# Graph attention with residual and normalisation: s and d computed first by a thin product, projection and V's tables in one stage behind it

## The diff under test

The first stage computes only s and d: the 8 columns of W a are the weights, turned x moves as 512 columns, and the result (8 rows) is copied to SBUF, stored for the rows of s, and turned back into PSUM. All sixteen groups of turned x stay in SBUF. Six units of masks are made in this stage. The second stage projects x again from there onto the 256 columns of W, VectorE multiplies both tables straight from PSUM, GpSimd only copies the two columns of exponentials, and the parts go through three staging buffers. Ten more units of masks are made with it. ScalarE unpacks these sixteen units as a plain copy. V's first eleven groups are loaded during the stage, and ScalarE makes the signs of the first pass's first four groups in it. In the first pass the other units are made at another pace. The prologue's loops are written out. Cut to its core:

```diff
...
-
-        xt = words(0, R * F).rearrange("p (r h o) -> p r h o", h=H, o=O)
-        Vst = [words(16384 + n * 2080, 2080).bitcast(fp16).rearrange("p (h b v) -> p h b v", h=H, b=B) for n in range(2)]
...
+        XW = B * F
+        xT = [words(g * XW, XW).rearrange("p (k b q) -> p k b q", k=KF, b=B) for g in range(NG)]
+        Vst = [words(start, 2080).bitcast(fp16).rearrange("p (h b v) -> p h b v", h=H, b=B) for start in (16384, 18464, 24144)]
...
-        sT = words(22096, H * P)[0:R, :].rearrange("r (h p) -> r h p", h=H)
+        sd = [words(24144 + n * CW, CW)[0:2 * H, :] for n in range(NS)]
...
-        xg = [late[:, n * B * F:(n + 1) * B * F].rearrange("p (b f) -> p b f", b=B) for n in range(2)]
-        xT = [late[:, (2 + n) * B * F:(3 + n) * B * F].rearrange("p (k b q) -> p k b q", k=KF, b=B) for n in range(2)]
+        xg = [late[:, n * XW:(n + 1) * XW].rearrange("p (b f) -> p b f", b=B) for n in range(NX)]
...
-        U1 = [late[:, n * UW:(n + 1) * UW].rearrange("p (h b v) -> p h b v", b=B, h=H) for n in range(2)]
-        U2 = [late[:, (2 + n) * UW:(3 + n) * UW].rearrange("p (h b v) -> p h b v", b=B, h=H) for n in range(2)]
+        U1, U2 = [[late[:, n * UW:(n + 1) * UW].rearrange("p (h b v) -> p h b v", b=B, h=H) for n in ns] for ns in ((0, 1), (2, 3))]
...
-        def xt_of(g):
-            return xt[:, bass.ds(g * B, B)].rearrange("p b h o -> p h b o")
+
+        def xt_of(n):
+            return acc[:, 2 * n:2 * n + 2, :].rearrange("p k n -> p (k n)").rearrange("p (b h o) -> p h b o", b=B, h=H)
...
             if s < NG:
-                return [k - UN for k in range(NG, UN) if (k - NG) * 2 // 3 == s]
+                return [k - UN for k in range(NG, UN) if (k - NG) * 4 // 5 == s]
...
+        EARLY = 6
+
+        def made_early(g):
+            return [k for k in range(EARLY) if 2 * k + 4 == g]
+
+        def made_with(g):
+            return [k for k in range(EARLY, NG) if -(-(k - EARLY) * 8 // 5) == g]
+
+
+        def stage(g):
+            return (g + 2) % 3
+
+        def staged(g):
+            return v_out[stage(g)], 16 * (g // 3 + 1)
+
+
+        def last_x_under(q):
+            return min(NG, -(-(VR + (q + 1) * SV // 2) // XW)) - 1
+
+
+        SIGNS_WITH = {9: 0, 11: 1, 13: 2, 15: 3}
...
-            with sp.Fori(0, NG // 4) as i:
-                for n in range(4):
-                    sp.wait_ge(xTp_done, 4 * i + n + 1)
-                    sp.dma_start(xg[n % 2], x_v[4 * i + n]).then_inc(x_in[n % 2], 16)
-                    sp.wait_ge(conv_done, 4 * i + n + 1)
-                    sp.dma_start(raw[:, n], adj_v[n % 2, 2 * i + n // 2]).then_inc(raw_in[n], 16)
-
-            for k in range(NG, NG + 4):
-                load(0, k)
+            def load_x(g):
+                sp.dma_start(xg[g % NX], x_v[g]).then_inc(x_in[g % NX], 16)
...
-            sp.wait_ge(s_out, 16)
-            load_rows(0, 0)
-            with sp.Fori(0, HALF) as i:
-                for n in range(2):
-                    sp.wait_ge(lo_done, 2 * i + n + 3)
-                    sp.dma_start(v_dram[:, 2 * i + n].rearrange("h p v -> p h v"),
-                                 Vst[n].rearrange("p h b v -> p h (b v)")).then_inc(v_out[n], 16)
-            sp.wait_ge(lo_done, NG + 2)
-            sp.wait_ge(U2_done, 2 * NG)
-            sp.wait_ge(hi_done, 2 * NG)
+            for g in range(NX):
+                load_x(g)
+            load(0, 0)
+            for g in range(NX, NG):
+                sp.wait_ge(xTp_done, g - NX + 1)
+                load_x(g)
+                if g % 2 == 1:
+                    load(0, (g - 3) // 2)
+            for k in range(NG // 2 - 1, EARLY + 4):
+                load(0, k)
+
             for g in range(NG):
-                sp.wait_ge(v_out[g % 2], 16 * (g // 2 + 2))
-                load_V(0, g)
+                sp.wait_ge(lo_done, g + 1)
+                sp.dma_start(v_dram[:, g].rearrange("h p v -> p h v"),
+                             Vst[stage(g)].rearrange("p h b v -> p h (b v)")).then_inc(v_out[stage(g)], 16)
+                for k in made_with(g):
+                    load(0, k + 4)
+                if g == 6:
+                    for n in range(NS):
+                        sp.wait_ge(s_out[n], 16 * NG // NS)
+                    sp.wait_ge(proj_done, 6)
+                    load_rows(0, 0)
+                for q in range(NG):
+                    if q < 11 and last_x_under(q) == g:
+                        sp.wait_ge(proj_done, g + 1)
+                        sp.wait_ge(*staged(q))
+                        load_V(0, q)
+            sp.wait_ge(*staged(NG - 3))
+            for q in range(11, NG):
+                sp.wait_ge(*staged(NG - 2 if q < NG - 1 else NG - 1))
+                load_V(0, q)
...
-            with pool.Fori(0, NG // 2) as i:
-                for n in range(2):
-                    g = 2 * i + n
-
-                    pool.wait_ge(scaled, 2)
-                    pool.wait_ge(lo_done, g + 1)
-                    nc.gpsimd.tensor_tensor(out=U2[n][:, :, :, 0:O], in0=xt_of(g), in1=e_of(e2, g),
-                                            op=ALU.mult).then_inc(U2_done, 1)
-                    nc.gpsimd.tensor_copy(U2[n][:, :, :, O], e_row(e2, g)).then_inc(U2_done, 1)
+            pool.wait_ge(scaled, 2)
+            for g in range(NG):
+                if g > 1:
+                    pool.wait_ge(lo_done, g - 1)
+                nc.gpsimd.tensor_copy(U1[g % 2][:, :, :, O], e_row(e1, g)).then_inc(ecol_done, 1)
+                nc.gpsimd.tensor_copy(U2[g % 2][:, :, :, O], e_row(e2, g)).then_inc(ecol_done, 1)
...
-            pool.wait_ge(lo_done, NG + 2)
-            pool.wait_ge(U2_done, 2 * NG)
+            pool.wait_ge(lo_done, NG)
+            for g in (NG - 3, NG - 2, NG - 1):
+                pool.wait_ge(*staged(g))
+            pool.wait_ge(ab_done, 1)
+
+            pool.wait_ge(neg_done, 14 + 4)
...
-            with act.Fori(0, NG // 2) as i:
-                for n in range(2):
-                    g = 2 * i + n
-                    act.wait_ge(xTp_done, g + 3)
-                    act.wait_ge(xt_done, g + 1)
-                    nc.scalar.activation(xT[n].rearrange("p k b q -> p (k b q)"),
-                                         acc[:, 0:2, :].rearrange("p k n -> p (k n)"), ACT.Copy).then_inc(xT_done, 1)
-
-            act.wait_ge(sTp_done, 1)
-            act.wait_ge(wx_done, 2)
-            nc.scalar.activation(sT.rearrange("r h p -> r (h p)"), acc[0:R, 0, 0:H * P], ACT.Copy).then_inc(sT_done, 1)
-            act.wait_ge(sT_done, 1)
-            act.dma_start(s_dram.rearrange("h (r p) -> r h p", p=P), sT).then_inc(s_out, 16)
+            def store_s(g):
+                act.wait_ge(sd_done, g + 1)
+                act.dma_start(s_dram[:, g * CW:(g + 1) * CW], sd[g % NS][0:H, :]).then_inc(s_out[g % NS], 16)
+
+
+
+            def keep_first(k):
+                act.wait_ge(tp_done, k + 3)
+                nc.scalar.activation(AT[:, k // 2, :, k % 2, :].bitcast(fp32), tp[:, k % 2, :].rearrange("p (b i) -> p b i", b=B),
+                                     ACT.Copy).then_inc(at_done, 1)
+
+            for g in range(NG):
+                act.wait_ge(xTp_done, g + 1)
+                nc.scalar.activation(xT[g].rearrange("p k b q -> p (k b q)"),
+                                     acc[:, g % 2 * 2:g % 2 * 2 + 2, :].rearrange("p k n -> p (k n)"), ACT.Copy).then_inc(xT_done, 1)
+                if g:
+                    store_s(g - 1)
+                for k in made_early(g - 2):
+                    keep_first(k)
+            store_s(NG - 1)
+            for k in made_early(NG - 2):
+                keep_first(k)
...
-            nc.scalar.activation(ab[:, :, :, 0], tN, ACT.Exp).then_inc(exp_done, 1)
-            nc.scalar.activation(ab[:, :, :, 1], tP, ACT.Exp).then_inc(exp_done, 1)
-            act.sem_inc(v_out[0], 16)
-            act.sem_inc(v_out[1], 16)
-            with act.Fori(0, NG // 2) as i:
-                for n in range(2):
-                    g = 2 * i + n
-                    act.wait_ge(U1_done, 2 * g + 2)
-                    act.wait_ge(U2_done, 2 * g + 2)
-                    act.wait_ge(v_out[n], 16 * i + 16)
-                    nc.scalar.activation(V_part(n, 0), rows_of(U1[n]), ACT.Copy, scale=1.0 / LOW).then_inc(hi_done, 1)
-                    nc.scalar.activation(V_part(n, 2), rows_of(U2[n]), ACT.Copy, scale=1.0 / LOW).then_inc(hi_done, 1)
+            nc.scalar.activation(ab[:, :, :, 0], tN, ACT.Exp)
+            nc.scalar.activation(ab[:, :, :, 1], tP, ACT.Exp).then_inc(ab_done, 1)
...
+            for g in range(NG):
+                n = g % 2
+                act.wait_ge(U_done, 2 * g + 2)
+                act.wait_ge(ecol_done, 2 * g + 2)
+                if g > 2:
+                    act.wait_ge(*staged(g - 3))
+                elif g == 0:
+
+                    for z in range(NS):
+                        act.wait_ge(s_out[z], 16 * NG // NS)
+                    act.wait_ge(sdT_done, NG)
```

(208 more changed lines are left out.)

## The program it belongs to

```python
xt = jnp.einsum('ni,hio->hno', x, W)
src = jnp.einsum('hnf,hf->hn', xt, a[:, :out_f])      # s in the kernel
dst = jnp.einsum('hnf,hf->hn', xt, a[:, out_f:])      # d in the kernel
e = jax.nn.leaky_relu(src[:, :, None] + dst[:, None, :], NEG_SLOPE)
mask = (adj_matrix > 0)[None, :, :]
e = jnp.where(mask, e, -jnp.inf)
attention = jax.nn.softmax(e, axis=2)
h_prime = jnp.einsum('hij,hjf->hif', attention, xt)
x = _layernorm(x + h_prime.transpose(1, 0, 2).reshape(n, heads * out_f), axis=-1)
```

## The kernel as it stood

| | before |
|---|---|
| time, median of 3 (lowest to highest) | 2274.01 us (2270.94 to 2274.95) |
| the profiled execution's own time | 2272.27 us |
| its span | 2270.7 us |
| busy: TensorE, VectorE, ScalarE, GpSimd | 91%, 92%, 89%, 6% |
| mean granted TensorE clock | 0.967 |
| moved by DMA | 469.42 MB, mean 207 GB/s |

### Profiler output for the unedited kernel

How to read it: one execution, slowest core, us unless ns; L and a number is a source line. 1 busy time by engine, 2 the same in 40 slices (tenths; PEclk the granted TensorE clock), 3 DMA queues, 4 the chain that set the end, 5 groups by cost and what they waited for, 6 DMA issues and landing times.

```text
span 2270.7 us, 79243 instructions
## 1 busy us (share of the span) xinstructions
PE 2074.1 (91%) x34180; PEld 2047.7 (90%) x34180; DVE 2098.6 (92%) x2334; ACT 2011.1 (89%) x2045; POOL 127.6 (6%) x88
## 2 busy tenths in 40 slices
PE   7702799999999999999999999999999999999996
PEld 6601799999999999999999999999999999999996
DVE  4587999999999999999999999999999999998785
ACT  2235699899999999999999999999999999999995
POOL 0063000001000000001000100001000100000000
PEclk9955999999999999999999999999999999999998
DMA  8647967776776667666766667666766667522310
GB/s 301 237 169 253 349 208 242 247 240 198 234 238 208 210 212 244 215 217 207 238 223 214 197 216 246 210 224 210 243 206 228 205 209 246 190 83 86 96 49 20
DMA packets 236561, 469.42 MB, mean 207 GB/s; under 512 B 14656, under 2 KB 23104, under 8 KB 236224
## 3 DMA queue, kind: packets, MB, share of 16 engines
q1 hardware_dynamic: 231600, 447.53, 59.5%
q0 software_dynamic: 4352, 16.78, 2.0%
q10 hardware_dynamic: 272, 0.13, 0.0%
HBM read 438.83 MB, written 25.56 MB: 205 GB/s over the span
## 4 chain that ended last, share of the span: by engine, by line
PE 51%; DVE 18%; ACT 11%; issue 8%; DVEq 1%; POOL 0%; ACTq 0%; POOLq 0%
PE acc L759 49%; ACT big L393 10%; DVE big L565 6%; DVE big L572 5%; PE tp L724 3%; DVE nat L487 1%; DVE big L557 1%; DVE stats L618 1%; ACT big L411 1%; DVE big L579 1%; DVE AT L501 1%; DVE nat L485 0%; DVE big L587 0%; ACT big L405 0%; DVE big L604 0%
## 5 line engine op out<-in xcount | busy, mean ns | idle before, releaser
L393 ACT ACTIVATE big<-big,d_all 128x1024 int8<-128x1024 f32 x1792 | 1895.7, 1140 | 88.2 <-PE acc L759 85.6
L759 PE MATMUL acc<-big 128*128 128x130 f16 x32768 | 1912.9, 220 | 29.9 <-DVE big L579 26.9
L759 PEld LDWEIGHTS acc<-big 128*128 128x128 fp8e5 x32768 | 1889.3, 98 | 39.3 <-issue 36.5
L565 DVE SCALAR_TENSOR_TENSOR big<-big,AT 128x1024 uint32<-128x1024 uint32 x512 | 632.8, 1236 | 70.7 <-ACT big L393 63.0
L572 DVE SCALAR_TENSOR_TENSOR big<-AT,big 128x1024 uint32<-128x1024 uint32 x512 | 632.5, 1235 | 4.5
L724 PE MATMUL tp<-ident,nat 128*128 128x128 f32 x1024 | 157.0, 276 | 129.2 <-DVE nat L485 113.1
L724 PEld LDWEIGHTS tp<-ident,nat 128*128 128x128 f32 x1024 | 109.9, 142 | 134.3 <-issue 126.6
L557 DVE TENSOR_SCALAR big<-big,d_all 128x1024 uint8<-128x1024 f32 x256 | 195.8, 765 | 0.0
L485 DVE TENSOR_SCALAR nat<-raw 128x2048 fp8e4<-128x2048 int32 x128 | 178.5, 1398 | 9.0 <-DMA raw<-in_adj_dram 8.5
L487 DVE TENSOR_SCALAR nat<-raw 128x2048 uint8<-128x2048 int32 x128 | 179.5, 1402 | 0.0
L501 DVE SCALAR_TENSOR_TENSOR AT<-AT,tp 128x512 uint32<-128x512 uint32 x224 | 157.4, 703 | 1.5
(11 more groups left out here) (48 smaller groups left out, 373.9 us busy)
## 6 DMA issues: line engine op xcount, KB each, us to landing
raw<-in_adj_dram SPq DMA_DIRECT2D x256, 1024.0 KB, 5.5
big<-v_parts SPq DMA_DIRECT2D x512, 260.0 KB, 3.6
v_parts<-big SPq DMA_DIRECT2D x16, 1040.0 KB, 4.2
big<-s_rows SPq DMA_DIRECT2D x32, 512.0 KB, 4.9
AT<-in_x_dram SPq DMA_DIRECT2D x16, 512.0 KB, 3.9
big<-in_x_dram POOLq DMA_DIRECT2D x8, 1024.0 KB, 7.7
out_dram<-big POOLq DMA_DIRECT2D x8, 1024.0 KB, 8.2
big<-in_L_gnn_W_dram SPq DMA_DIRECT2D x2, 128.0 KB, 2.7
```

Of the source, the lines that this page charges most:

```text
L393: return nc.scalar.activation(sgn[:, g % NB, b, :], srow[:, h % 2, :], ACT.Sign, bias=dflat[:, r:r + 1], scale=-1.0)
L565: nc.vector.scalar_tensor_tensor(out=word(sgn, g % NB), in0=word(sgn, g % NB), scalar=EDGE[plane], in1=edges(g), op0=ALU.bitwise_and, op1= ...
L759: return nc.tensor.matmul(acc[:, k, o:o + 2 * VO], m[:, g % NB, b, t * P:(t + 1) * P], Vr[:, v:v + 2 * VO], start=opens, stop=False, skip_ ...
```

## Expected

TensorE was taken to bound the first stage before the change, VectorE the table stage after it. Tables ending 33 us sooner, most of 6 us of idling and some 5 us in the first pass made about 44 us: 2230 us, range 2214 to 2252.

## Measured

The kernel now needs 2.6% less time.

| | before | after |
|---|---|---|
| time, median of 4 each (lowest to highest) | 2272.48 us (2270.61 to 2274.95) | 2213.06 us (2212.36 to 2213.66) |
| ratio to before, 95% interval | | 0.9741 [0.9729, 0.9753] |
| span of the profiled execution | 2270.7 us | 2212.1 us |
| busy: TensorE, VectorE, ScalarE, GpSimd | 91%, 92%, 89%, 6% | 95%, 94%, 91%, 4% |
| mean granted TensorE clock | 0.967 | 0.988 |

The kernel became 59.4 us faster. The spans differ by 58.6 us. The rows of the kernel after that answer to the earlier trace rows, busy time by stretch: PE, PEld, DVE, ACT, POOL, then PEclk, DMA share, GB/s.

The account below looks back on a forecast made before the run.

Parts of the forecast that it names:

- The first stage would end near 65 us: First stage: sixteen groups at 3.4 us each, thin product an estimated 1.9 us a group, end near 65 us.
- The thin product was priced by the columns that move: First stage: four matmul instructions of 512 columns replace sixteen of 264, an estimated 1.9 instead of 3.9 us a group.
- VectorE binds the table stage and takes over GpSimd's table: Table stage: VectorE makes both tables and both low parts; the tables end at 171 instead of 203.7 us.
- A wait of 6 us for GpSimd's first operation: Table stage: GpSimd's late start after its all-reduce, 11.76 us before, probably stays and costs some 6 us.
- The 93 us of VectorE's operations: Table stage: four operations a group at 4.9 us, 79 us in all, plus ten conversions, 14 us.
- The 2 us for store waits: Table stage: a little for store waits moves the tables' end from 169 to 171 us.
- GpSimd's half of the tables costs VectorE 1.22 us more a group: Table stage: a table takes VectorE 1.22 us, and it now makes both tables of each group.
- Early signs save most of 6 us: Between tables and first masks: signs made early remove most of VectorE's 6 us of idling.
- the slower pace in the first pass some 5 us: First pass: the slower pace of conversions saves some 5 us more.
- It would turn slower only if DMA bound the table stage at 187 GB/s: Table stage: some 31 MB at 187 GB/s would take 166 us, giving about 2300 us; chance of slower 0.04.
- 44 us: Whole kernel: total saving from an earlier tables' end, less idling before the first masks and a slower conversion pace.
- its 33 us: Start to the tables' end: tables end at 171 instead of 203.7 us, 33 us sooner.

## Afterwards

### Why the prediction was right about the cause and too cautious about the size

The kernel took 2213.06 us instead of 2272.48 us. **The main cause is that the projection left the first stage, where TensorE sets the pace, for the table stage, where TensorE had stood idle and VectorE sets it.** With the same projection also issued in the first stage, and all else of the change in place, the kernel took 2270.28 us, ratio 0.9993 to the kernel before: 57 us back. There d's maximum came at 122.74 us, against 64.32 us without that work and 101.49 us before. That these 57 us are nearly the whole gain is partly chance, since that run has the thin product on top of the projection: of the gain itself 37.2 us lie before the maximum, and 21.4 us behind it come from other parts of the change (below).

- *The first stage would end near 65 us, bound by TensorE with a thin product of 1.9 us a group.* Right. The thin product took 1.88 us, a group without masks 3.18 us instead of 5.35 us, and the maximum came at 64.32 us, 37.2 us sooner.
- *The thin product was priced by the columns that move: four instructions of 512.* That came out here, but the prediction did not ask which operand moves, so it was partly luck. With the operands exchanged (turned x as the weights, the 8 columns of W a moving) the kernel took 2240.03 us, and the maximum came at 90.10 us. The reason is the level of TensorE's clock (it has two, 1.2 and 2.4 GHz), not the weight loads: the same eight transposes that turn a group of x took 1.95 us in that run and 1.07 us in one group of it. With one unread 512-column matmul added to each of its groups they took 1.09 us, and the maximum came at 70.39 us, with more work (2227.93 us, but from 2223.66 to 2251.3 us, so that the times alone don't tell these two runs apart). In the kernel after, the turns fell from 1.65 us each for the first two groups to 1.09 us right behind the first product of 512 columns.
- *VectorE binds the table stage and takes over GpSimd's table; 101 us from 70 to 171 us.* VectorE does bind the stage; this sum was the step that failed: the stage took 89.5 us, from 68.4 to 157.9 us. Three terms were too large. A wait of 6 us for GpSimd's first operation was taken over from the kernel before and didn't come: it had belonged to GpSimd's multiplication (with that alone gone from the kernel before, GpSimd's first operation came 3.9 us instead of 11.76 us after its all-reduce), and the copy that now comes first started 0.04 us behind VectorE's first table. The 93 us of VectorE's operations were summed from durations; back to back the table operations start 1.13 to 1.15 us apart where each lasts 1.21 to 1.24 us, so about 86 us were enough (89.5 less the 3.2 us in which VectorE waited: 2.7 us for the projection, 0.5 us for ScalarE). The 2 us for store waits were not paid either. Only those 3.2 us of waits stand against it.
- *GpSimd's half of the tables costs VectorE 1.22 us more a group.* It cost nothing net there, as the kernel before with this one part alone shows: 2258.04 us, 14 us faster. VectorE's own multiplication had taken 1863 ns in the mean beside GpSimd's and took 1225 ns without it, and its copy of 16 elements 175 instead of 1045 ns. About 8 us of the 14 were GpSimd's late start, the rest a group of 5.17 instead of 5.66 us. In the kernel after, this part was not taken back by itself. The Trainium skill's page "SBUF — State Buffer" (Who interferes with whom) says that a VectorE instruction with two inputs in SBUF contends with a GpSimd instruction that reads SBUF. The multiplication's 1863 and 1225 ns agree with it; the copy has one input, so this sentence doesn't account for its 1045 ns. In the kernel after one of the multiplication's inputs comes from PSUM, and it takes 1220 ns; whether that matters no run shows, since GpSimd only copies there.
- *Early signs save most of 6 us, the slower pace in the first pass some 5 us.* Measured from the traces: 6.05 and 6.7 us. Which part of the change saves the 6.7 us was not tried by itself; in that pass VectorE's waits for masks' data fell by 3.4 us (7.2 to 3.8) and those for ScalarE's signs by 2.3 us (2.6 to 0.3).
- *It would turn slower only if DMA bound the table stage at 187 GB/s.* That was what the stage had asked for before, not a limit: it moved 239 GB/s from 64 to 110 us and 343 GB/s from 110 to 158 us after. Nor do the stores matter through the third staging buffer: with two the kernel took 2213.36 us, since ScalarE's 34.8 us of waiting for stores reached VectorE as 2.8 us, and the first pass gave those back.

Together 37.2 + 0.7 + 8.0 + 6.05 + 6.7 = 58.6 us, the difference of the spans. The forecast had 44 us (33 to the tables' end, 6, and 5); its 33 us were 45.8 us. The missing 14.6 us are, but for rounding, the table stage's 11.5 us, 1.6 us of its earlier start, and 1.8 us of the last two terms.

### What to carry to other kernels

Read for each stage which engine never waits, and look for work on it that a neighbouring stage could do on the same engine while it stands idle there: here TensorE's busy time grew from 2074.1 to 2108.5 us, and the kernel became 2.6% faster. To sum a stage that one engine binds, take the distances between the starts of back-to-back operations, not their durations, and ask of every operation moved off GpSimd what it had cost VectorE beside it. An engine that is busy all the time may still run at its lower level: compare the duration of one unchanged instruction between kernels before believing a count of instructions.

### What the runs showed of the hardware that was not expected

- With x as the weights of the thin product and 8 columns moving, TensorE was busy 10.00 of 10 us and yet took 1.95 us for eight transposes of x, from the start of the stage on, the same as later at a granted clock of 0.50 (the 1.2 GHz level). The clock's column said 1.00 in the earlier stretch. The Trainium skill's page "TensorE: Matmul & The Clock Gate" (Seeing it yourself) warns that the trace's clock events have been seen to be unreliable; the turn's 1.95 us at a column of 1.00 and at 0.50 agree with that.
- Adding an unread matmul of 512 columns to each of those groups shortened them from 5.0 to 3.67 us.
- GpSimd's first multiplication behind its all-reduce of partitions started 11.76 us after it; a small copy in its place started 3.9 us after it, when its data were ready, in the same loop. Why the multiplication started late no run shows.
- A VectorE copy of 16 elements a partition took 1045 ns in the mean beside GpSimd's multiplication (1.91 us in some groups, 0.18 us in the others), six times the 175 ns without it.
